# The bias row of a category table as one fp32r pass over two rows, and one chunk turned earlier

### Which function is being tuned?

```python
t = target[:, None, :]                      # 512 x 50 x 128, broadcast
x = concat([t, seq_emb, t - seq_emb, t * seq_emb])
scores = relu(x @ aw1 + ab1) @ aw2 + ab2    # then masked
hist_feat = softmax(scores) weighed sum of seq_emb
sparse = stack([like, view, item_id, item_img, hist_feat])   # 5 fields of 128
se = sparse * sigmoid(relu(mean(sparse) @ se_w1 + se_b1) @ se_w2 + se_b2)
dnn_in = concat([se, products of fields])   # 1920 columns = 15 blocks of 128
xc = dnn_in
for i in range(2):
    xc = dnn_in * (xc @ cross_K[i] + cross_bias[i]) + xc
h = gelu(ln(xc @ w1 + b1)); h = gelu(ln(h @ w2 + b2))
y = sigmoid(h @ w3 + b3)
```

### What was edited?

The bias row is now held twice, in partitions 0 and 32 of `b0_rows`. A new block on VectorE, `table_bias`, writes the rounded value of bias plus 1 to row 0 of `table`, the remainder to row 32, and zeros between them, and marks both rows in `mark`, now of 33 rows and fp32r. It runs at chunk 1 of the first tile, behind `chunk_product(2)`. The bias pass reads `mark` and `table` over 33 rows. An addition and two memsets of VectorE's prologue are gone; one small DMA is added. Separately, TensorE turns chunk 4 directly behind the scores of chunk 3, ahead of early products 13 and 14, its hidden layer comes ahead of early product 15, and ScalarE's copy of chunk 4 moves with it.

```diff
-            mark = r.put("mark", [1, P])
+            mark = r.put("mark", [LOW + 1, P], F32R)
-            b0_row = x0b[1][0:1, :]
+            b0_rows = x0b[1][0:LOW + 1, :]
-            late(b0_row[:, :], a['L0_rec_cross_bias'][0:1, :])
+            for p in (0, LOW):
+                late(b0_rows[p:p + 1, :], a['L0_rec_cross_bias'][0:1, :])
...
             chunk_exp(3)
+            chunk_copy(4)
             early_out(13)
             early_out(14)
-            chunk_copy(4)
             early_out(15)
...
-            v.done(nc.vector.memset(mark[:, :], 0.0))
-            v.done(nc.vector.tensor_scalar(b0_row[:, :], b0_row[:, :], 1.0, None, ALU.add))
-            v.done(nc.vector.memset(marks(mark[:, :])[:, :, MARK:MARK + 1], 1.0))
...
+            def table_bias():
+                v.done(nc.vector.memset(f32(mark[:, :]), 0.0))
+                v.done(nc.vector.memset(f32(table[0:LOW + 1, :]), 0.0))
+                v.wait()
+                for p in (0, LOW):
+                    v.done(nc.vector.memset(marks(f32(mark[p:p + 1, :]))[:, :, MARK:MARK + 1], 1.0))
+                    v.done(nc.vector.tensor_scalar(table[p:p + 1, :], b0_rows[p:p + 1, :], 1.0, None, ALU.add))
+                v.wait()
+                low = table[LOW:LOW + 1, :]
+                v.done(nc.vector.scalar_tensor_tensor(out=low, in0=b0_rows[LOW:LOW + 1, :], scalar=1.0,
+                                                      in1=f32(low), op0=ALU.add, op1=ALU.subtract))
...
                     chunk_product(n + 1)
                 if n == 0:
                     constants()
+                if n == 1:
+                    table_bias()
+                    CATE_COLS = v.n
...
-                mm(table_acc(h, j), mark[:, :], b0_row[0:1, at:at + w], start=True, stop=False)
+                mm(table_acc(h, j), mark[:, :], table[0:LOW + 1, at:at + w], start=True, stop=False)
...
             chunk_scores(3)
+            chunk_turn(4)
             early(13)
             early(14)
-            chunk_turn(4)
+            chunk_hidden(4)
             early(15)
-            chunk_hidden(4)
             chunk_scores(4)
```

More of the change, by code:

```diff
@@ L996, in _ @@
                                              vec[:, NR:NR + LV].unsqueeze(1).broadcast_to([P, 3, LV])))
-            CATE_COLS = v.n
             def lo_part(to, of, hi):
```

### Where does the old version spend its time?

The page is one execution under the profiler, slowest core; times in us unless marked ns, Lnnn a source line. Parts: engine busy times, 40 slices in busy tenths (PEclk is TensorE's granted clock), DMA queues, the critical chain, the costliest instruction groups (busy, mean ns, idle before and its releaser), DMA issues.

```text
span 555.8 us, 6581 instructions
## 1 busy us (share of the span) xinstructions
PE 524.5 (94%) x2382; PEld 356.9 (64%) x2382; DVE 329.1 (59%) x639; ACT 207.9 (37%) x374; POOL 203.1 (37%) x219
## 2 busy tenths in 40 slices
PE   3799999898999999999999889999999999999997
PEld 2445643564555554555555677788888888888885
DVE  2444668457688887776596998536446345352235
ACT  2254452335445344454415764313122132131314
POOL 6777777777777777777000000000000000000011
PEclk9588999999899999899999999999999999999999
DMA  5974569865477776777658986532432432323000
GB/s 124 286 273 128 195 218 359 314 208 178 140 260 236 243 228 201 242 234 242 198 170 306 337 282 193 151 107 71 112 101 72 131 83 76 110 57 114 1 1 0
DMA packets 61887, 97.00 MB, mean 175 GB/s; under 512 B 9479, under 2 KB 40262, under 8 KB 61855
## 3 DMA queue, kind: packets, MB, share of 16 engines
q1 hardware_dynamic: 55327, 83.20, 46.1%
q0 software_dynamic: 6528, 13.38, 8.8%
HBM read 88.69 MB, written 7.87 MB: 174 GB/s over the span
## 4 chain that ended last, share of the span: by engine, by line
PE 51%; POOL 31%; issue 11%; DVE 5%; DMA 1%; ACT 1%; POOLq 0%; SPq 0%; DVEq 0%; ACTq 0%
POOL seq L671 30%; PE pA L1710 9%; PE pA L1712 9%; PE pA L1711 9%; PE pA L1601 5%; PE pH L1601 2%; PE pT L1752 2%; PE pT L1754 2%; PE pT L1753 2%; DVE k_split L1000 2%; PE pH L1453 1%; DMA seq<-in_L_rec_item_table,idx 1%; PE pT L1433 1%; PE pM L1575 1%; POOL fv L663 1%
## 5 line engine op out<-in xcount | busy, mean ns | idle before, releaser
L671 POOL DMA_INDIRECT seq<-in_L_rec_item_table,idx x200 | 194.1, 970 | 61.0 <-issue 61.0
L681 POOL TENSOR_TENSOR spread<-spread,minus_half 128x1 f32<-128x1 f32 x8 | 4.4, 550 | 282.7 <-DVE spread L1372 282.7
L1601 PE MATMUL pA<-k_slot,x0T 128*128 128x512 f32 x220 | 98.1, 585 | 0.0
L1710 PE MATMUL pA<-x,w_hi 128*128 128x512 f32 x225 | 87.9, 391 | 0.0
L1712 PE MATMUL pA<-x,w_lo 128*128 128x512 f32 x225 | 87.6, 389 | 0.0
L1711 PE MATMUL pA<-x,w_hi 128*128 128x512 f32 x225 | 87.6, 389 | 0.0
L823 ACT CAST w_hi<-w_raw 128x1920 fp32r<-128x1920 f32 (+1 forms) x19 | 32.7, 1723 | 126.2 <-PE pA L1712 106.8
L1601 PEld LDWEIGHTS pA<-k_slot,x0T 128*128 128x128 f32 x220 | 40.6, 195 | 37.6 <-issue 35.2
L1221 DVE SCALAR_TENSOR_TENSOR xf<-pA,vec,x0T 128x512 f32<-128x512 f32 x15 | 11.3, 751 | 76.1 <-PE pA L1712 76.1
L1000 DVE TENSOR_TENSOR w_lo<-w_raw,w_hi 128x1920 fp32r<-128x1920 f32 (+1 forms) x19 | 38.9, 2046 | 19.9 <-ACT w_hi L823 19.9
L1710 PEld LDWEIGHTS pA<-x,w_hi 128*128 128x128 f32 x225 | 42.2, 188 | 9.3 <-issue 0.6
(11 more groups left out here) (233 smaller groups left out, 765.0 us busy)
## 6 DMA issues: line engine op xcount, KB each, us to landing
k_slot<-in_L_rec_cross_K SPq DMA_DIRECT2D x48, 512.0 KB, 5.0
k_slot<-in_L_rec_cross_K SPq DMA_DIRECT2D x48, 448.0 KB, 4.2
w_raw<-in_L_rec_cross_K SPq DMA_DIRECT2D x14, 960.0 KB, 5.6
early_rows<-k_slot SPq DMA_DIRECT2D x8, 512.0 KB, 2.9
w_raw<-in_L_rec_w SPq DMA_DIRECT2D x5, 768.0 KB, 4.6
early_rows<-k_slot SPq DMA_DIRECT2D x8, 448.0 KB, 2.7
seq<-in_L_rec_item_table,idx POOLq DMA_INDIRECT x200
mix_rows<-early_rows SPq DMA_DIRECT2D x6, 512.0 KB, 5.1
```

Source lines behind the costliest of these rows:

```text
L671: nc.gpsimd.indirect_dma_start(seq[n % RING][:, q, :], None, items, bass.IndirectOffsetOnAxis(ap=idx[:, t, s0 + q:s0 + q + 1], axis=0))\
L1601: ins = mm(accs[j], x0T[:, t, k, :], slots[slot_of(u)][:, j * BANK:j * BANK + acc_width(2 * h + j)], start=False, stop=(k == KT - 1))
L1710: mm(acc, hi, x1[:, :, 0, k, :], start=(k == 0), stop=False)
```

### What were the times without the change?

| | before |
|---|---|
| measured, median of 3 | 557.73 us |
| profiled execution | 557.59 us, span 555.8 us |
| TensorE busy | 524.5 us (94%) |
| VectorE busy | 329.1 us (59%) |
| ScalarE busy | 207.9 us (37%) |
| GpSimd busy | 203.1 us (37%) |
| longest single line of the chain that ended last | gathers, L671, 30% |
| passes of the bias row, L1543 | 8 records of 481 to 692 ns, from 87.3 us |

### What happened to the run time?

Change in run time: +0.38%.

The kernel after takes 560.47 us (median of 9 runs, 559.95 to 563.09), the kernel before in the same rounds 559.01 us (556.32 to 561.04). The ratio is 1.0038 with a 95% interval of 1.0020 to 1.0056: slower by 0.4%, inside the forecast range and almost on its 560.2 us. The profiled execution took 561.55 us, span 559.7 us, against 557.59 and 555.8 us before.

The account below looks back on a forecast made before the run. Two nearly level streams, GpSimd's gathers and TensorE in program order, set the time to about 230 us. 4.7 − 0.7 − 1.2 = 2.8 us lost, less a few tenths, gave 560.2 us (0.4% slower), range 556.8 to 562.8.

Parts of the forecast that it names:

- The pause ahead of the scores of chunk 2: New VectorE block of 6.5 us delays act_h; scores of chunk 2 start near 68.4, not 63.69 us: 4.7 us lost.
- The earlier turn of chunk 4: Chunk 4 turned ahead of early products 13 and 14: of the 1.1 us scores wait on act_h, 0.7 us saved.
- The bias pass recovers a few tenths: Table stage: fp32r pass saves TensorE three or four microseconds, but VectorE limits the first tile's turn; a few tenths count.
- a wait of 0.6 us for VectorE: Placed before the first tile's turn, behind the table stage; read as meaning little of the bias pass saving counts.
- The 1.2 us that are given back at the gathered rows: TensorE's only wait for gathered rows, before a chunk's turn up to about 230 us, absorbs 1.2 us of earlier loss.

Follow-up runs that it names:

- the four memsets: Kernel before plus a VectorE block of four memsets of 33 x 1920 behind the product of chunk 2: 569.06 us, ratio 1.0170.

### Why was the prediction right, and where its terms were off?

**The main cause.** The change puts about 7 us of new VectorE work (58.79 to 65.90 us) in front of act_h of chunk 2, and this work delays both streams that set the first 230 us. TensorE stood still for 4.93 us and then ran at half clock; the GpSimd gathers beside the two additions and the subtraction took 2.10 and 2.57 us in place of 0.94, and the last gather of the program started at 266.1 us in place of 262.8. An equal block alone, on the kernel before, took 564.9 us against 558.7. The rest of the change gives most of it back, so that 0.4% is left. With the long memsets of this work moved into the prologue and the additions and the subtraction left out, and all other parts of the change in place, the ratio to the kernel before was 0.9998 (0.9982 to 1.0014), against 1.0038 (1.0020 to 1.0056) for the change. In the profiled execution of the change TensorE, the later of the two streams, waited for no gathered row: there the delay of the gathers is hidden behind TensorE's own.

**The pause ahead of the scores of chunk 2: the mechanism and the wait were right.** The forecast priced the new block from rows at 6.5 us and the delay of the scores of chunk 2 at 4.7 us. The block took 7.11 us: the long memset 1.66 us (priced 1.75), the additions 1.41 and 1.15 (2.30), the subtraction 2.15 as priced, and the small memsets and waits 0.7 (0.3). TensorE waited 4.93 us. From the turn of chunk 2 to its scores it took 12.02 us, 5.1 more than the 6.93 before.

**Its price was too small.** The forecast ended the loss with the wait. Behind the wait the granted clock was 0.50 from 66.8 to 72.0 us and 0.57 to 74.6 us, where the kernel before had 1.00; ten score matmuls took 2.29 us, not 1.17. From the turn of chunk 2 to that of chunk 3 TensorE took 19.89 us (54.79 to 74.68) against 11.41 (56.76 to 68.17): 8.5 us lost, 5.1 up to the scores and 3.4 behind their start, not 4.7. With five matmuls put into the pause the clock stayed at 1.00 and chunk 3 was turned 3.0 us earlier. The Trainium skill says in "TensorE: Matmul & The Clock Gate", under "What's actually happening", that activity releases TensorE's clock from a throttled default and that it goes back after idleness; the fall within the pause (granted 0.72 from 61.9 to 66.8 us, then 0.50) agrees.

**The earlier turn of chunk 4 gives 0.7 us: right.** From the scores of chunk 3 to those of chunk 4 it took 10.99 us before and 10.33 after. Alone it gives nothing at the end: 558.9 us, ratio 1.0001.

**The bias pass recovers a few tenths: too small, on a row read at the wrong place.** The forecast took a wait of 0.6 us for VectorE as standing before the turn of the first tile, and so TensorE's table work as off the path. That wait is at 177.50 us, before the turn of the second tile. Before the turn of the first tile (98.43 us) TensorE did not wait at all: it began 0.9 us after VectorE had finished, right behind its own last table product, so its table work was in part on the path. After the change the turn follows VectorE by 0.1 us, with a wait of 1.17 us, and the stage is 1.07 us shorter. In the two kernels that had a block in front of act_h but the old pass and order (the block alone, and the four memsets) the clock also fell in this stage, and the stage was 1.65 and 5.0 us longer than before; in the kernels with the new pass it stayed at 1.00. Whether the pass or the order keeps it up was not separated.

**The 1.2 us that are given back at the gathered rows: the wrong size, for a reason worth knowing.** The forecast let the one wait of TensorE for gathered rows, 1.18 us at the turn of chunk 16 of the kernel before, absorb 1.2 us of the loss. But that execution was late from the start: chunk 2 was turned at 56.76 us. Three other kernels have the same instructions up to there, and turned it at 55.10 (only chunk 4 moved), 55.00 (the block alone) and 56.72 us (the four memsets). In the two late ones the granted clock from 36 to 40 us was 0.83 and 0.80, in the two early ones 1.00; why an execution takes one course or the other is open. With only chunk 4 moved TensorE waited for rows 7.6 us in all. TensorE thus has more room before the gathers than the one profile of the kernel before shows, and a good part of the 8.5 us disappears in it.

**The step that was missing: the gathers.** The forecast took them as a stream that nothing in the change touches. With the same operations moved to where VectorE waited anyway, so that TensorE's pause was gone, the kernel took 560.3 us, against 560.5 for the change: the gathers were late (last start 266.0 us) and TensorE waited 3.15 us for them at the turn of chunk 4 and 3.53 us at that of chunk 16. With the additions and the subtraction left out as well it took 559.2 us, ratio 0.9998 to before; the last gather started at 262.1 us, and chunk 4 was turned 3.2 us earlier, without a wait. The step in time between these two, 1.1 us, is within the intervals of the two ratios; the turns are from one profile of each. The Trainium skill says in "SBUF — State Buffer", "Who interferes with whom", that VectorE's faster `tensor_scalar` modes, and instructions with two inputs in SBUF against GpSimd instructions that read it, contend with GpSimd for a shared port pair, and that an instruction with at most one input in SBUF outside those modes does not. The long gathers beside the additions (1.41 and 1.15 us, for as many columns as the subtraction passes in 2.15 us) and beside the subtraction, and the usual 0.94 us beside the memset, agree.

**How the sum came out.** The forecast was 4.7 − 0.7 − 1.2 = 2.8 us, less a few tenths. The profiled pair has, up to the turn of chunk 19: a start that is 2.0 us earlier at chunk 2, of which most is the late course of the profiled kernel before; +8.5 for pause and clock; −0.7; −1.1; +0.1 from chunk 5 to 15; −1.3 from chunk 15 to 16, where the wait for rows is gone; and −0.2 behind it. That is +3.4 us (269.74 to 273.12); the tail adds 0.5. The timed runs say 0.4%, some 2 us. So the forecast loss of about 2.5 us was near, and its 560.2 us nearer still because the kernel before took 559.01 us in these rounds and not the 557.73 from which the forecast started. That closeness is luck in part: the loss on TensorE was undersized by 3.8 us, and what TensorE's room before the gathers and the table stage give was undersized as well.

**What stays open.** A kernel with TensorE's pause and the new pass, but with gathers left alone, was not run. The late gathers alone held the median at 560.3 us. That the pause alone would do so with the new pass too is argued, from the profile of the change, in which TensorE waits for no row; how much would be left of the loss is not shown.

### What carries over to other kernels?

When two engines run level, a saving or a loss on one is worth little until the other has been looked at too: price new work against both, and remember that it can slow an engine that it shares no data with. Read the slack between them from more than one execution: here the same instructions reached chunk 2 at 55.0 or at 56.7 us. Look up where a wait stands before it is used as a sign; the 0.6 us above belonged to another tile. A block put into a chain that TensorE waits for costs its wait and the slow matmuls behind it.

### What was not expected of the hardware?

- A pause of TensorE of 4.9 us was followed by about 7 us at a granted clock of 0.50 to 0.57. A wait of 3.53 us for gathered rows was followed by ten turns in 2.39 us in place of 1.29.
- One-row VectorE operations of 1920 columns (1.15 to 2.15 us) stretched GpSimd's gathers from 0.94 to 2.1 and 2.6 us; four memsets of 33 x 1920 (1.66 us each) left the gathers beside them at 0.94 us.
- The table stage with one-row fp32 passes ran at a granted clock of 1.00 in the kernel before and at 0.71 (90 to 105 us) in the one with the memsets, with the same TensorE instructions.
